# Routing the first feed-forward of a two-layer model in two halves of 16 tiles

## The diff under test

The 32 tiles are routed in two halves of 16. Each half has its own places, 39 blocks at most (78 in all, where there were 71), its own part of `xs` and `ys` and its own semaphore for the 32 scatters. The front, the picks and the places of the first half come ahead of the shared expert. The second half's statistics, norms, transposes and logits stand between the first groups of the shared expert, its picks and places between later ones. GpSimd issues the first half's scatters with the second half's scales and low parts between them, then the second half's. SyncE loads the first half's chunks after the first 32 scatters have landed, the second half's after the others. The output ring of the blocks moves from the normalized x to a buffer of the shared expert, since the normalized x is still to be scattered.

```diff
-NBLK = (2 * B * P + E0 * (P - 1)) // P
-NCHUNK = -(-NBLK // CHUNK)
-NSLOT = NCHUNK * CHUNK
+HALF = B // 2
+HBLK = (2 * HALF * P + E0 * (P - 1)) // P
+HCHUNK = -(-HBLK // CHUNK)
+HSLOT = HCHUNK * CHUNK
+NBLK, NCHUNK, NSLOT = 2 * HBLK, 2 * HCHUNK, 2 * HSLOT
...
+def slot_of(k):
+
+    return k // HBLK * HSLOT + k % HBLK
...
+def chunk_blocks(c):
+
+    first = c // HCHUNK * HBLK
+    return first + CHUNK * (c % HCHUNK), first + min(CHUNK * (c % HCHUNK + 1), HBLK)
...
-            y_out = xn[:, CHUNKS_IN * CHUNK:(CHUNKS_IN + CHUNKS_OUT) * CHUNK]
+            y_out = hid[:, 2:4].rearrange("p r (c n) -> p (r c) n", n=P)
...
-                    sp.wait_ge(self.scattered, 16 * 2 * B)
-                    for c in range(CHUNKS_IN):
-                        load(c)
...
                     for c in range(NCHUNK):
+                        if c % HCHUNK == 0:
+                            sp.wait_ge(self.scattered[c // HCHUNK], 16 * 2 * HALF)
+                        if c == 0:
+                            for first in range(CHUNKS_IN):
+                                load(first)
                         if c + CHUNKS_IN < NCHUNK:
-                            sp.wait_ge(s["bx_tr"], CHUNK * (c + 1))
+                            if (c + CHUNKS_IN) // HCHUNK == 1:
+                                sp.wait_ge(self.scattered[1], 16 * 2 * HALF)
+                            sp.wait_ge(s["bx_tr"], chunk_blocks(c)[1])
                             load(c + CHUNKS_IN)
...
+                    def scatter(b):
+                        h = b // HALF
+                        pool.wait_ge(s["slot"], h + 1)
+                        for n in range(2):
+                            pool.indirect_dma_start(
+                                self.xs[:], bass.IndirectOffsetOnAxis(self.slots[:, b, n:n + 1], 0), xn[:, b], None,
+                            ).then_inc(self.scattered[h], 16)
+
...
                     pool.wait_ge(self.cleared_rows, 16 * G)
-                    pool.wait_ge(s["slot"], 1)
+                    pool.wait_ge(s["xn"], G // 2)
+                    for b in range(HALF):
+                        scatter(b)
+                        g = G // 2 + (b - 2) // 3
+                        if (b - 2) % 3 == 0 and b >= 2 and g < G:
+                            scales(g)
+                        g = G // 2 + (b - 6) // 3
+                        if (b - 6) % 3 == 0 and b >= 6 and g < G:
+                            x_low(g)
                     pool.wait_ge(s["xn"], G)
-                    for b in range(B):
-                        for n in range(2):
-                            pool.indirect_dma_start(
-                                self.xs[:], bass.IndirectOffsetOnAxis(self.slots[:, b, n:n + 1], 0), xn[:, b], None,
-                            ).then_inc(self.scattered, 16)
+                    for b in range(HALF, B):
+                        scatter(b)
...
+                        if g < G // 2:
+                            copy_xT(G // 2 + g)
+                        if g == G // 2:
+                            probabilities(1)
...
+                    for g in range(G // 2):
+                        norm(g)
+                        if g + 2 < G // 2:
+                            statistics(g + 2)
+                    split_weights(0)
+                    route(0)
+                    statistics(4)
+                    places(0)
+                    block_experts(0)
                     for g in range(G):
...
+                        lows(g)
+                        split_weights(g + 1)
+                        if g < G // 2:
+                            if g < 3:
+                                statistics(5 + g)
+                            norm(4 + g)
+                        if g == 0:
                             split_biases()
...
+                        if g == 4:
+                            route(1)
+                        if g == 5:
+                            places(1)
+                            block_experts(1)
+                            gates()
                         if g > 1:
                             accumulate(g - 2)
...
-                    prefix()
-                    pe.wait_ge(s["xT"], G)
+                    prefix(0)
+                    pe.wait_ge(s["xT"], G // 2)
                     for g in range(G):
+                        if G // 2 < g + 4 <= G:
+                            logits(g + 3)
+                        if g == 5:
+                            prefix(1)
                         down(g)
                         if g > 0:
                             transpose_out(g - 1)
+                        if g < G // 2:
+                            transposes(G // 2 + g)
                         if g + 2 < G:
                             up(g + 2)
```

More of the change, by code:

```diff
@@ L125, in build @@
             self.cleared_rows = nc.alloc_semaphore(name="cleared_rows")
-            self.scattered = nc.alloc_semaphore(name="scattered")
+            self.scattered = [nc.alloc_semaphore(name=f"scattered{h}") for h in range(2)]
             self.half = self.sb("half", [P, 8])
@@ L785, in ffn0 @@
         experts_in = [self.sem(f"f0_experts_in{r}") for r in range(2)]
-        UP_BANK, OUT_BANK, T_BANK, MISC_BANK, PFX_BANK = 0, 4, 5, 6, 7
+        UP_BANK, OUT_BANK, T_BANK, XT_BANK, PFX_BANK = 0, 4, 5, 6, 7
         U_BANKS, H_BANKS, X_BANKS, A_BANKS = (0, 1), (2, 3), (5, 6), (4, 7)
-        XT_BANKS = (5, 4)
+        XT_BANKS = (5, 4, 5, 4) + (XT_BANK,) * (G // 2)
+        LOGIT_COL = 2 * E0 * HALF
         SH = E0
@@ L829, in ffn0 @@
             rtot = sb("rtot", [P, B])
-            run = spare[:, 2 * E0 * B:3 * E0 * B]
-            pos = self.temp[:, 3, 0:E0 * B]
+            run = spare[:, 2 * E0 * HALF:3 * E0 * HALF]
+            pos = self.temp[:, 3, 0:E0 * HALF]
             small = sb("small", [P, 10, E0])
             slotf = sb("slotf", [P, B, 2])
-            after = sb("after", [1, NSLOT, E0 - 1], BF16)
-            blockf = sb("blockf", [1, NSLOT])
+            after = sb("after", [1, HSLOT, E0 - 1], BF16)
+            blockf = sb("blockf", [1, HSLOT])
             block_of = sb("block_of", [1, NSLOT], U32)
@@ L862, in ffn0 @@
             order = (SH,) + tuple(range(E0))
+            tiles = [slice(HALF * h, HALF * (h + 1)) for h in range(2)]
             with nc.Block() as block:
@@ L993, in _, with probabilities @@
                     nc.scalar.activation(b2s[:], ps[:, PFX_BANK, P + SH:P + SH + 1], ACT.Copy).then_inc(s["b2_out"], 1)
-                    for g in range(G):
+                    def probabilities(h):
+                        act.wait_ge(s["logit_mm"], G // 2 * (h + 1))
+                        c = LOGIT_COL + E0 * HALF * h
+                        nc.scalar.activation(prob[:, tiles[h]].rearrange("p b e -> p (b e)"), ps[:, PFX_BANK, c:c + E0 * HALF],
+                                             ACT.Sigmoid).then_inc(s["prob"], 1)
+                    for g in range(G // 2):
                         copy_xT(g)
@@ L997, in _ @@
                             split_weights(0)
[L998 to L1001, removed]
+                    probabilities(0)
                     for g in range(G):
@@ L1089, in pick @@
+                    def pick(h, n, src, m):
+                        turn = 2 * h + n + 1
+                        nc.vector.tensor_reduce(top[:, n, tiles[h]], src, AX, ALU.max).then_inc(s["top"], 1)
+                        dve.wait_ge(s["top"], turn)
+                        nc.vector.tensor_tensor(eq, src, over_e(top[:, n, tiles[h]]), ALU.is_equal).then_inc(s["eq"], 1)
+                        dve.wait_ge(s["eq"], turn)
                         nc.vector.tensor_tensor(eq, eq, rank, ALU.mult).then_inc(s["rank"], 1)
-                        dve.wait_ge(s["rank"], n + 1)
@@ L1091, in pick @@
-                        nc.vector.tensor_reduce(best[:, n], eq, AX, ALU.max).then_inc(s["best"], 1)
-                        dve.wait_ge(s["best"], n + 1)
-                        nc.vector.tensor_tensor(m[:], rank, over_e(best[:, n]), ALU.is_equal,
+                        dve.wait_ge(s["rank"], turn)
+                        nc.vector.tensor_reduce(best[:, n, tiles[h]], eq, AX, ALU.max).then_inc(s["best"], 1)
+                        dve.wait_ge(s["best"], turn)
+                        nc.vector.tensor_tensor(m[:, tiles[h]], rank, over_e(best[:, n, tiles[h]]), ALU.is_equal,
@@ L1094, in pick, with route @@
                                                 ).then_inc(s["m0" if n == 0 else "m1"], 1)
-                    def route():
-                        dve.wait_ge(s["prob"], 1)
+                    def route(h):
+                        dve.wait_ge(s["prob"], h + 1)
                         dve.wait_ge(s["iota"], 4)
-                        pick(0, prob[:], m0)
-                        dve.wait_ge(s["m0"], 1)
+                        pick(h, 0, prob[:, tiles[h]], m0)
+                        dve.wait_ge(s["m0"], h + 1)
@@ L1101, in route @@
```

(120 more changed lines are left out.)

65 lines of the change are left out of this document (31 added, 34 removed).

## The computation

```python
normed = hidden_states * jax.lax.rsqrt(var + 1e-08) * norm_weight
shared = jnp.maximum(normed @ sw1 + sb1, 0.0) @ sw2 + sb2
flat = normed.reshape(-1, d)
probs = jax.nn.sigmoid(flat @ router_w.T)
scores, idx = jax.lax.top_k(probs, 2)                       # 2 of 8 experts
w = scores / (jnp.sum(scores, axis=-1, keepdims=True) + 1e-06)
comb = jnp.zeros((T, 8)).at[jnp.arange(T)[:, None], idx].add(w)
h = jnp.maximum(jnp.einsum('td,edh->teh', flat, ew1) + eb1[None], 0.0)      # 128 -> 512
eo = jnp.einsum('teh,eho->teo', h, ew2) + eb2[None]                         # 512 -> 128
routed = jnp.einsum('teo,te->to', eo, comb)
return shared + routed
```

## The kernel as it stood

| | before |
|---|---|
| median of 3 runs | 878.32 us (875.55 to 884.09) |
| the profiled execution's own time | 877.43 us |
| its span | 875.7 us |
| busy TensorE, VectorE, ScalarE, GpSimd | 704.2, 535.7, 504.4, 313.7 us |
| first instruction of the feed-forward | at 213.44 us |
| first and last scatter issued | at 263.0 and 344.6 us |
| first block on TensorE | at 379.95 us |
| first instruction of the second attention | at 561.01 us |

### One profiled run, no edit

The page is one execution under the profiler, slowest core; times in us unless marked ns, Lnnn a source line. Parts: engine busy times, 40 slices in busy tenths (PEclk is TensorE's granted clock), DMA queues, the critical chain, the costliest instruction groups (busy, mean ns, idle before and its releaser), DMA issues. The chain is left out here.

```text
span 875.7 us, 19029 instructions
## 1 busy us (share of the span) xinstructions
PE 704.2 (80%) x6502; PEld 518.9 (59%) x6526; DVE 535.7 (61%) x1341; ACT 504.4 (58%) x802; POOL 313.7 (36%) x495
## 2 busy tenths in 40 slices
PE   6899999995696310889999999736487889998897
PEld 5556666663675200678888888724255656665553
DVE  6788887773976001545555555455687788776663
ACT  4368888884475011845555555512286778887343
POOL 5845554312717776000000000267565552212110
PEclk8989999998579655899999999867699999999799
DMA  6697645511103111202211121356736654600011
GB/s 204 96 147 152 112 102 101 103 54 34 42 0 119 53 52 66 82 16 62 61 49 50 49 68 31 92 132 108 118 75 103 96 91 66 86 13 1 13 37 49
DMA packets 69616, 65.37 MB, mean 75 GB/s; under 512 B 8050, under 2 KB 60564, under 8 KB 69268
## 3 DMA queue, kind: packets, MB, share of 16 engines
q1 hardware_dynamic: 56036, 51.03, 29.1%
q0 software_dynamic: 4096, 8.40, 3.7%
q10 hardware_dynamic: 9392, 4.73, 2.0%
HBM read 21.16 MB, written 15.66 MB: 42 GB/s over the span
## 5 line engine op out<-in xcount | busy, mean ns | idle before, releaser
L555 DVE TENSOR_REDUCE a_negmax<-psum 128x4 f32<-128x512 f32 x256 | 164.4, 684 | 6.2 <-PE psum L669 5.2
L425 ACT ACTIVATE temp<-psum 128x1024 f32<-128x1024 f32 x128 | 131.2, 1025 | 23.2 <-PE psum L680 11.6
L1229 DVE TENSOR_TENSOR f_h_lo<-psum,f_h_hi 128x512 fp32r<-128x512 f32 x71 | 49.1, 692 | 83.1 <-ACT f_h_hi L1037 83.1
L669 PE MATMUL psum<-a_k_stack,a_q_stack 96*128 96x256 bf16 x512 | 82.7, 281 | 14.9 <-DVE a_negmax L555 13.2
L694 PE MATMUL psum<-temp,a_v_st 128*18 128x128 f32 x2048 | 82.4, 279 | 6.9 <-ACT temp L425 2.5
L680 PE MATMUL psum<-a_q_stack,a_k_stack 128*128 128x128 bf16 x1024 | 80.1, 222 | 4.3 <-ACT temp L425 2.9
L680 PEld LDWEIGHTS psum<-a_q_stack,a_k_stack 128*128 128x128 bf16 x1024 | 61.5, 99 | 27.9 <-issue 27.6
L307 POOL MEMSET a_nm_cols<- 128x256 bf16 x2 | 0.6, 312 | 215.4 <-POOLq L94 215.4
L647 PE MATMUL psum<-scratch,attn_w 128*128 128x512 f32 x96 | 59.1, 702 | 22.4 <-ACT scratch L396 10.9
L694 PEld LDWEIGHTS psum<-temp,a_v_st 128*18 128x18 f32 x2048 | 46.9, 98 | 49.1 <-issue 40.3
L950 POOL DMA_INDIRECT xs<-scratch,slots x64 | 63.4, 990 | 35.2 <-issue 35.2
(11 more groups left out here) (227 smaller groups left out, 1685.2 us busy)
## 6 DMA issues: line engine op xcount, KB each, us to landing
a_k_stack<-a_k_parts SPq DMA_DIRECT2D x192, 64.0 KB
a_q_stack<-a_q_parts SPq DMA_DIRECT2D x96, 128.0 KB
xs<-zeros ACTq DMA_DIRECT2D x8, 576.0 KB, 4.6
f_w_in<-in_f_w SPq DMA_DIRECT2D x18, 256.0 KB
scratch<-xs SPq DMA_DIRECT2D x18, 256.0 KB, 3.1
ys<-scratch SPq DMA_DIRECT2D x17, 256.0 KB, 2.4
scratch<-in_ctx SPq DMA_DIRECT2D x16, 256.0 KB
x<-in_x SPq DMA_DIRECT2D x8, 256.0 KB, 6.0
```

The lines of the kernel that those rows point to most:

```text
L425: nc.scalar.activation(pt[:, unit].rearrange("p a b t -> p (a b t)"), ps[:, P2_BANK:P2_BANK + 2].rearrange("p a n -> p (a n)"), ACT.Exp, s ...
L555: nc.vector.tensor_reduce(negmax[:, b % 2, :, 2 * unit:2 * unit + 2].rearrange("p n b -> p b n"), ps[:, P1_BANK + unit % 2].rearrange("p ( ...
L669: last = nc.tensor.matmul(ps[:, P1_BANK + unit % 2, 2 * j * P:2 * (j + 1) * P], q_cols(b, blk, STACK_ROWS), k_cols(b, blk, STACK_ROWS, sli ...
L1229: nc.vector.tensor_tensor(h_lo[:, n % 2], ps[:, H_BANKS[n % 2]], h_hi[:, n % 2], ALU.subtract,).then_inc(s["bh_lo"], 1)
```

## Expected

The prediction took the feed-forward to wait on its scatters, which stall signals between engines. Its terms, 5 + 32 - 17 + 10 = 30 us of gain, led from 878 to 848 us, range 815 to 881 us.

## On the chip

Change in run time: +0.65%.

Over 37 runs each, the changed kernel takes 879.91 us (median) and the kernel before 877.30 us; the medians are 0.3% apart. The ratio is 1.0065, with a 95% interval of 1.0042 to 1.0087; it leaves out the executions that took over 1.5% longer than their kernel's fastest. So the change costs between 0.3 and 0.9 per cent. The profiled execution took 881.4 us, with a span of 879.7 us (877.43 and 875.7 us before).

The account below looks back on a forecast made before the run.

Parts of the forecast that it names:

- The idle time is a stall and not a wait for rows: Shared expert beside the 64 scatters: signals between engines stall while GpSimd issues without pause; some 55 of 60 us lost.
- The first run, with other GpSimd work between the scatters, does not stall: First 32 scatters (about 41 us), beside the shared expert: GpSimd's other work between them breaks up the run.
- The second run stalls the engines for 20 to 25 us: Second 32 scatters, beside the shared expert's last groups and the blocks: some 20 to 25 us stall, leaving 32 us gain.
- Seven blocks cost 17 us: Blocks of the feed-forward: 78 in place of 71, at 2.47 us each, lose 17 us.
- Half of the front ahead of the shared expert gains 17 us, and the other half's front costs 12 us between the groups: Shared expert's start: first low parts about 17 us earlier, less some 12 us of VectorE and ScalarE time; 5 us gain.
- The clock and the overlap give back 10 us: Start of the blocks: a clock that stays up and a fuller overlap take 10 us off the added blocks' loss.

## Review

### Why the prediction was wrong

The prediction was 848 us, a gain of 30 us, and the kernel lost 2.6 us. It summed five things: 5 us from a front of which half lies ahead of the shared expert (a start 17 us earlier, less 12 us for the other half's front between the groups), 55 us from the end of a stall of the shared expert beside the scatters, less about 23 us for a stall that would come back with the second run of scatters, less 17 us for seven more blocks, plus 10 us for a higher clock and a fuller overlap at the start of the blocks.

**The cause of the outcome.** The changed kernel reaches its first block 34.65 us earlier than the old one (345.30 against 379.95 us) and gives all of it back: 17.3 us for seven more blocks of 2.47 us, and 20.6 us among the first blocks, which stall beside the second run of scatters (219.00 us from the first block to the second attention, less the old kernel's 181.06 us and the 17.3 us). The 34.65 us are so few because the second half's front between the groups of the shared expert cost about 42 us where 12 us were forecast. In the traces, in which the new feed-forward began 1.7 us later, the second attention comes 3.3 us later.

- *The idle time is a stall and not a wait for rows.* Right, and more so than it was put. With two short GpSimd operations (1.5 us) after every six scatters and nothing else, the old kernel took 864.68 us in place of 877.68 us: its shared expert added its last group at 307.59 us, and TensorE waited for rows only after that. What had held it up was TensorE's signals beside the unbroken run of scatters. The size was too small: without the stall the first block could have begun at about 308.5 us (an estimate: that last add, and the 0.9 us from the last add to the first block in the two kernels' traces), some 71.5 us ahead of 379.95 us, and not 55 us. That the rest was so well covered is luck.
- *The first run, with other GpSimd work between the scatters, does not stall.* Right. When part of that work was moved ahead of the run, which then had 14 scatters in a row, ScalarE got a signal of TensorE some 12 us late and the time was 884.06 us.
- *The second run stalls the engines for 20 to 25 us.* Right in size: 20.6 us, all of it ahead of the second block's bias product; from there on each block takes 2.47 us. With pauses in that run alone the kernel took 869.84 us, 0.9930 of the old one, where it has 1.0065 without, and 12.9 of the 20.6 us stayed. So that the scatters without a break are the cause is shown for a part of it.
- *Seven blocks cost 17 us.* Right: 17.4 us when the old kernel ran 78 blocks.
- *Half of the front ahead of the shared expert gains 17 us, and the other half's front costs 12 us between the groups.* This is the step that failed, in both of its figures. The low parts of the shared expert's first group came 5.1 us earlier (248.88 against 253.94 us), not 17 us: the prediction took the second group's row at 262.84 us for the first, and so missed that the old kernel had the first group's low parts ahead of its places. The other half's front cost about 42 us and not 12 us: from the first low parts to the first block the new kernel needs 96.4 us, the old one with pauses about 54.4 us (254.13 us to the 308.5 us above). It was priced as busy time of two engines, and it costs waits: ScalarE stands for about 52 us between 244 and 346 us, against 7.2 us beside the old kernel's shared expert with pauses (262 to 308 us). Of these, 34.8 us stand ahead of the four copies of the second half's transposed tiles. Ahead of the first it is 19.4 us, of which VectorE waited 7.7 us for a scale that stood in GpSimd's order behind six scatters; ahead of each of the others it is about 5 us, and their transposes stand in TensorE's order behind a group's down product. With the scales first and pauses in both runs the first copy came 8 us earlier and the kernel took 859.53 us, but 12.0 us ahead of the first copy and 4 to 6 us ahead of each of the others remained.
- *The clock and the overlap give back 10 us.* Nothing came of it, and no row had shown the term: the first blocks began inside the stall, and the granted clock was 0.50 from 360 to 370 us. In the old kernel the first block needed 5.35 us from its transposes (379.95 us) to its bias product (385.30 us), and the next followed every 2.47 us.

The terms account for the miss. Up to the first block, 17 - 12 + 55 = 60 us were forecast, and 5.1 - 42.0 + 71.5 = 34.6 us came: the front fell short by 42 us, and a stall that was sized 16.5 us too small hid a part of that. Of the 25 us that were missing there, and the 10 us of the clock, 2 us came back in a milder second stall: 33 us, which is the distance from a gain of 30 us to the 3.3 us lost in the trace.

What stays open is what in a run of scatters keeps TensorE's signals back. It set in some 14 us into the run of the old kernel, but some 26 us into the second run of the new one, so the length of a run alone does not decide it. Pauses also make the run slower (97.9 us in place of 82.6 us for the 64 scatters of the old kernel), and no run tells the break from the lower rate. Waiting for landed scatters within the run was not tried. That the later waits of about 5 us come from TensorE's order is read from the trace; no run moved the transposes.

### What to carry to other kernels

When TensorE, ScalarE and VectorE are idle beside a run of indirect DMAs, look whether what the waiting instruction needs was done long before: if its signal is late, first break up the run with a few other GpSimd operations, which brought 13 us here for a few added lines, before restructuring the work around it. Price work that is moved between the steps of a pipeline by the waits that it adds in each engine's order, not by its busy time; an engine that issues DMAs is a queue too, and what stands behind six of them arrives some 11 us later. Before an earlier start is counted as a gain, see which group's row it is counted from. And when operations are taken out of such a run, ask whether they were the pauses that kept it harmless.

### What the runs showed of the hardware

- TensorE's signals to ScalarE and VectorE came up to 17 us late in the changed kernel while GpSimd issued indirect DMAs of 128 rows at 1.26 us each without a break. In the old kernel one came 61.6 us late (transposes that ended at 288.94 us, taken up at 350.55 and 350.61 us), and ScalarE's waits for signals of this kind were 47.0 us in one group of instructions. Signals from ScalarE to TensorE in the same stretch were taken up at once: the late ReLU of 361.12 us ended at 361.72 us, and TensorE's next transposes began at 361.77 us.
- With two other GpSimd operations, 1.5 us together, after every six such DMAs all four timed executions of the old kernel took 863.83 to 870.27 us, and in the profiled one ScalarE was busy for 20.00 of 20 us beside the DMAs; one operation of 0.2 us brought a time under 857 us in two of ten executions. In the changed kernel the two operations left 12.9 us of 20.6 us of stall among its blocks.
- The first scatter of the new kernel took 4.80 us where the later ones take 0.96 us; it began with VectorE's subtractions in SBUF (248.88 us). In the old kernel the first scatter beside the same subtractions took 1.62 us, so these do not explain it, and its cause stays open.
